# Local scores on two row halves of the TensorE array, first loads split and reordered, steps reordered

### Which function is being tuned?

```python
def reference(x, ...):                       # x: (2, 1024, 128)
    xn = layernorm(x)
    # branch 1: multi-query attention over all 1024 rows, 8 heads of 64, one k and one v
    a = layer_norm(xn) * g
    q, k, v = l2norm(a @ Wq) * 4, l2norm(k_of(a @ Wkv)) * 4, v_of(a @ Wkv)
    s = layer_norm((softmax(q @ k.T) @ v) @ Wout) * out_g
    # branch 2: two layers of local attention and a gated MLP
    y = xn
    for l in range(2):
        h = shift_token(y)                   # half of the features come from the row before
        q, k, v = split(h @ wqkv[l])         # 8 heads of 64
        q, k = rotary_xpos(l2norm(q) * qs, l2norm(k) * ks)
        # window of 64 rows, each looks at its own window and the one before, masked
        y = y + local_attention(8 * q, k, v) @ wo[l]
        h = layer_norm(shift_token(y)) * lg + lb
        a, gate = split(h @ w1[l] + b1)
        y = y + (a * gelu(gate)) @ w2[l] + b2
    return x + s * silu(y)
```

### What does the change do?

- Queries are kept as transposed, without zeros (`qT` in place of `qz`), with one copy. A score matmul takes the 64 partitions of one head (64 rows of the array). A `scores` step is now a whole tile, 5 steps in place of 10; the heads in partitions 0 to 63 (even) go to PSUM bank 0, those in 64 to 127 (odd) to bank 1, and from there on `maximum` to `take` go by even and odd heads. The rows of `wo` are permuted on the host to match, and waits and buffer numbers follow.
- In the projections of the first tile and of the special unit the piece of 64 output partitions is cut into two of 32.
- The load of layer 0's `wqkv` is split into three, that of `rope` into two, and the list of loads has another order.
- The memset of `qz` goes.
- SCHEDULE has the same kinds of steps in another order.

```diff
@@ -11,49 +11,48 @@
-    fill.2 fill.1 xstats.0 xstats.1 xroot.0 xroot.1 xnorm.0 turnx.0 lanes.0 early.0 project.0 nroot.0 xnorm.1
-    square.0 raw.0 acopy.0 project.1 turnx.1 raw.1 table.0 lengths.0 sine.0 sine.1 root.0 xstats.2 lanes.1
-    square.1 projectv.0 lengths.1 acopy.1 cosine.0 cosine.1 early.1 project.2 rotate.0 rotate.1 keep.0 q.0
-    project.3 square.2 qsq.0 root.1 norm.0 square.3 qlen.0 table.1 norm.1 raw.2 T.0 project.4 xroot.2 T.1
-    copyqk.0 cosine.2 lengths.2 lengths.3 scores.0 raw.3 xnorm.2 copyqk.1 sine.2 projectv.1 keep.1 qroot.0
-    maximum.0 aturn.2 acopy.2 exp.0 qunit.0 scores.1 maximum.1 sine.3 nroot.1 cosine.3 weights.0 root.2 fill.3
-    root.3 rotate.2 kv.0 raw.4 rotate.3 exp.1 weights.1 ksq.0 probs.0 klen.0 fill.4 kvals.0 qT.0 square.4
-    qTcopy.0 project.5 probs.1 table.2 copyprobs.0 q.1 copyprobs.1 raw.5 kroot.0 square.5 norm.2 norm.3
...
+    xstats.0 xroot.0 xnorm.0 xstats.1 turnx.0 early.0 lanes.0 fill.2 fill.1 project.0 raw.0 square.0 xroot.1
+    xnorm.1 turnx.1 project.1 projectv.0 nroot.0 table.0 lengths.0 sine.0 raw.1 sine.1 early.1 lanes.1
+    square.1 xstats.2 acopy.0 project.2 keep.0 lengths.1 cosine.0 root.0 root.1 cosine.1 projectv.1 square.2
+    acopy.1 project.3 xroot.2 raw.2 square.3 project.4 table.1 rotate.0 rotate.1 norm.0 T.0 norm.1 lengths.2
+    lengths.3 T.1 keep.1 root.2 copyqk.0 q.0 copyqk.1 raw.3 sine.2 root.3 scores.0 xnorm.2 aturn.2 cosine.2
+    fill.3 maximum.0 maximum.1 nroot.1 qsq.0 acopy.2 rotate.2 fill.4 exp.0 exp.1 square.4 cosine.3 norm.2 kv.0
+    ksq.0 project.5 qlen.0 weights.0 weights.1 sine.3 klen.0 kroot.0 lengths.4 probs.0 rotate.3 norm.3 probs.1
+    copyprobs.0 copyprobs.1 values.0 take.0 values.1 take.1 kvals.0 T.2 T.3 copyqk.2 copyqk.3 table.2 raw.4
...
@@ -205,7 +204,7 @@
         rn = sb("rn", [P, 2, HEADS])
         rot = sb("rot", [P, 2, half])
         rqk = sb("rqk", [P, 2, half])
-        qz = sb("qz", [P, 2, LATER, P])
+        qT = sb("qT", [P, 2, PAIRS, P])
         kT = sb("kT", [P, VALUES, PAIRS, P + HALF])
         v_own = sb("v_own", [P, VALUES, HEADS, DH])
         v_mix = sb("v_mix", [P, VALUES, HEADS, DH])
@@ -244,7 +243,7 @@
 
         arrived = {}
         for name in ("x_front", "x_own", "x_others", "ident", "shifts", "masks", "identh", "vec", "rope0", "rope1", "scales0", "scales1", "wq", "wkv", "wout",
-                     "wqkv0", "wqkv1", "wo0", "wo1", "w1", "w2"):
+                     "wqk0_first", "wqk0_second", "wv0", "rope00", "wqkv1", "wo0", "wo1", "w1", "w2"):
             arrived[name] = sem("arrived_" + name)
         out_written = sem("out_written")
         cleared = sem("cleared")
@@ -346,14 +345,6 @@
             if count > 0:
                 eng.wait_ge(counter, count)
 
-        def attended(w):
-
-            return w + 1 if w < ROW_UNIT else w
-
-        def before(w):
-
-            return attended(w - 2 if w - 2 != ROW_UNIT else w - 4)
-
         def tile_of(w):
 
             l, f, _ = UNITS[w]
@@ -362,6 +353,18 @@
         def output_of(n):
 
             return n if n < TILES else n - 1
+
+        def tile_at(v):
+
+            return v // 2 if v // 2 < TILES else v // 2 + 1
+
+        def head_of(v, i):
+
+            return 2 * i + v % 2
+
+        def taken_before(u):
+
+            return (2 * TILES if u == ROW_UNIT else 2 * output_of(tile_of(u))) - 1 + u % 2
 
 
         TURNS = ((0, 0, FRONT * P), (0, FRONT * P, OWN * P), (1, 0, 2 * P), (1, 2 * P, P))
@@ -421,11 +424,14 @@
             xw = WINDOW_TILES * P
             for dst, src, name in (
                 (x_in[:, 0:FRONT, :], x[0:FRONT * P, :].rearrange("(t p) d -> p t d", p=P), "x_front"),
+                (consts[:, 0:SHIFTS], consts_in[:, 0:SHIFTS], "ident"),
+                (wqkv_sb[:, 0, 0:INNER], wqkv[:, 0, 0:INNER], "wqk0_first"),
                 (x_in[:, FRONT:WINDOW_TILES, :], x[FRONT * P:xw, :].rearrange("(t p) d -> p t d", p=P), "x_own"),
-                (consts[:, 0:SHIFTS], consts_in[:, 0:SHIFTS], "ident"),
-                (wqkv_sb[:, 0, :], wqkv[:, 0, :], "wqkv0"),
                 (qk_scale[:, 0], scales_in[:, 0], "scales0"),
-                (rope[:, 0:TILES], rope_in[:, 0:TILES], "rope0"),
+                (rope[:, 0], rope_in[:, 0], "rope00"),
+                (wqkv_sb[:, 0, INNER:2 * INNER], wqkv[:, 0, INNER:2 * INNER], "wqk0_second"),
+                (wqkv_sb[:, 0, 2 * INNER:QKV], wqkv[:, 0, 2 * INNER:QKV], "wv0"),
+                (rope[:, 1:TILES], rope_in[:, 1:TILES], "rope0"),
                 (x_in[:, WINDOW_TILES:SLOTS, :], x[xw:, :].rearrange("(t p) d -> p t d", p=P), "x_others"),
                 (vec[:, :], vec_in, "vec"),
                 (wkv_sb[:, :], wkv, "wkv"),
@@ -461,7 +467,6 @@
             pool.memset(hT[:, :, 0:1], 0.0)
             pool.memset(kT[:, 0, :, P:P + HALF], 0.0)
             pool.memset(v_mix[:, 0, :, :], 0.0)
-            pool.memset(qz[:, :, :, :], 0.0)
             pool.memset(row_q[:, :, :], 0.0)
             pool.memset(row_pr[:, :], 0.0)
             pool.memset(ones[:, :], 1.0)
@@ -512,7 +517,7 @@
 
                     l, f = u // TILES, u % TILES
                     pool.wait_ge(arrived[("scales0", "scales1")[l]], 16)
-                    pool.wait_ge(arrived["rope1" if l and f == 0 else "rope0"], 16)
+                    pool.wait_ge(arrived[("rope1" if l else "rope00") if f == 0 else "rope0"], 16)
                     pool.tensor_tensor(table[:, l, f], rope[:, f if f else l * TILES], qk_scale[:, l, 1 if f == 0 else 0],
                                        ALU.mult).then_inc(table_scaled, 1)
                 elif kind == "add" and u % SLOTS < POOL_SLOTS:
@@ -627,30 +632,29 @@
 
                             act.activation(kT[:, 0, pairs, P + HALF - EXTRA:P + HALF], q_ps[:, :, 0:EXTRA], ACT.Copy)
 
-                        need(act, f_scores, before(u))
-                        act.activation(qz[0:HALF, u % 2, 0:LATER:2, :], q_ps[0:HALF], ACT.Copy)
-                        act.activation(qz[HALF:P, u % 2, 1:LATER:2, :], q_ps[HALF:P], ACT.Copy)
+                        o = output_of(n)
+                        need(act, f_scores, o - 1)
+                        act.activation(qT[:, o % 2, pairs, :], q_ps, ACT.Copy)
                     if n + 1 < VALUES:
                         act.activation(kT[:, n + 1, pairs, P:P + HALF], k_ps[:, :, HALF:P], ACT.Copy)
                     act.activation(kT[:, n, pairs, 0:P], k_ps, ACT.Copy).then_inc(f_qkT, 1)
                 elif kind == "exp":
-                    act.wait_ge(f_less_max, attended(u))
-                    need(act, f_weightsT_psum, before(u))
+                    act.wait_ge(f_less_max, u + 1)
+                    need(act, f_weightsT_psum, u - 1)
                     for h in range(LATER):
                         cols = slice(h * P, (h + 1) * P)
                         final = act.activation(pr[:, u % 2, cols], psY[:, u % 2, cols], ACT.Exp, bias=less[:, u % 2, h:h + 1],
                                                accum_out=weight_sum[:, u % 2, h:h + 1])
                     final.then_inc(f_exps, 1)
                 elif kind == "copyprobs":
-                    act.wait_ge(f_weightsT_psum, attended(u))
-                    need(act, f_products, before(u))
+                    act.wait_ge(f_weightsT_psum, u + 1)
+                    need(act, f_products, u - 1)
                     act.activation(prT[:, u % 2, :, :], psY[:, u % 2, :], ACT.Copy).then_inc(f_weightsT, 1)
                 elif kind == "take":
-                    n, s = tile_of(u), UNITS[u][2]
-                    act.wait_ge(f_products, attended(u))
-                    need(act, f_linear, output_of(n) - 1)
-                    act.activation(oT[:, output_of(n) % 2, s * 2:s * 2 + 2, :], psY[:, u % 2, 0:2 * P],
-                                   ACT.Copy).then_inc(f_taken, 1)
+                    o, r = u // 2, u % 2
+                    act.wait_ge(f_products, u + 1)
+                    need(act, f_linear, o - 1)
+                    act.activation(oT[:, o % 2, r * 2:r * 2 + 2, :], psY[:, r, 0:2 * P], ACT.Copy).then_inc(f_taken, 1)
                 elif kind == "rowexp":
                     act.wait_ge(r_less, 1)
                     act.activation(row_pr[:, HALF - 1:P], psY[0:HEADS, 0, HALF - 1:P], ACT.Exp,
@@ -832,13 +836,13 @@
                     DVE.tensor_tensor(t, t, rn[:, u % 2, :].unsqueeze(2).to_broadcast([P, HEADS, DH]),
                                       ALU.mult).then_inc(f_unit, 1)
                 elif kind == "maximum":
-                    dve.wait_ge(f_scores, attended(u))
-                    need(dve, f_exps, before(u))
+                    dve.wait_ge(f_scores, u // 2 + 1)
+                    need(dve, f_exps, u - 1)
                     DVE.tensor_reduce(less[:, u % 2, :], heads(psY[:, u % 2, :], LATER), AX.X, ALU.max,
                                       negate=True).then_inc(f_less_max, 1)
                 elif kind == "weights":
 
-                    dve.wait_ge(f_exps, attended(u))
```

(96 more changed lines are left out.)

### What did one profiled run look like?

The page is one execution under the profiler, slowest core; times in us unless marked ns, Lnnn a source line. Parts: engine busy times, 40 slices in busy tenths (PEclk is TensorE's granted clock), DMA queues, the critical chain, the costliest instruction groups (busy, mean ns, idle before and its releaser), DMA issues.

```text
span 141.9 us, 3000 instructions; the slowest of 8 cores (136.7 to 141.9 us)
## 1 busy us (share of the span) xinstructions
PE 124.3 (88%) x996; PEld 76.6 (54%) x998; DVE 99.2 (70%) x224; ACT 94.6 (67%) x252; POOL 88.1 (62%) x94
## 2 busy tenths in 40 slices
PE   6809988999919999999899898999999999899860
PEld 2201233585517777666534575574767767657550
DVE  2530799999594877691765988558989778467663
ACT  4000778697855898978838937688989379962710
POOL 6442599999969054982066989972972484286010
PEclk9965899999995999999999999999999999999999
DMA  4899999330000003000000000203000000000000
GB/s 81 145 224 251 337 290 292 99 78 3 2 0 5 0 0 74 5 0 0 0 0 5 2 0 7 62 12 74 5 18 18 0 5 0 2 0 14 9 0 21
DMA packets 4847, 7.58 MB, mean 53 GB/s; under 512 B 672, under 2 KB 2720, under 8 KB 4832
## 3 DMA queue, kind: packets, MB, share of 16 engines
q1 hardware_dynamic: 4832, 7.39, 20.4%
HBM read 5.82 MB, written 0.13 MB: 42 GB/s over the span
## 4 chain that ended last, share of the span: by engine, by line
PE 33%; POOL 28%; issue 15%; DVE 8%; ACT 7%; DMA 6%; SPq 1%; POOLq 1%; ACTq 0%; DVEq 0%
POOL rot L535 7%; POOL pool_sum L527 6%; DMA wqkv_sb<-in_wqkv 6%; POOL rn L497 5%; PE psY L1095 5%; PE psV L991 5%; PE psS L976 3%; POOL q_rn L497 2%; POOL table L516 2%; PE psX L1051 2%; ACT pr L641 2%; PE psZ L1072 2%; PE psX L1193 2%; ACT p L584 2%; POOL frs L497 2%
## 5 line engine op out<-in xcount | busy, mean ns | idle before, releaser
L527 POOL TENSOR_TENSOR pool_sum<-pool_sum,p 128x512 f32<-128x512 f32 x16 | 21.2, 1324 | 4.5 <-ACT p L584 2.8
L497 POOL TENSOR_TENSOR rn<-ss,neg_half 128x8 f32<-128x8 f32 x11 | 19.8, 1810 | 6.7 <-DVE ss L817 6.6
L535 POOL TENSOR_TENSOR rot<-raw,table 128x256 f32<-128x256 f32 x22 | 18.2, 847 | 7.6 <-ACT raw L599 7.4
L584 ACT ACTIVATE p<-psS 128x512 f32<-128x512 f32 x32 | 18.3, 613 | 4.6 <-PE psS L976 2.5
L976 PE MATMUL psS<-qT,kT 128*128 128x512 f16 x64 | 17.9, 380 | 0.2 <-ACT p L584 0.2
L641 ACT ACTIVATE pr<-psY,less 128x128 f32<-128x128 f32 x40 | 14.1, 379 | 4.2 <-DVE less L837 4.2
L991 PE MATMUL psV<-p,a_values 128*64 128x256 f32 x128 | 14.9, 383 | 0.0
L816 DVE TENSOR_REDUCE ss<-sq 128x8 f32<-128x512 f32 x11 | 7.4, 674 | 7.1 <-ACT sq L604 7.1
L604 ACT ACTIVATE sq<-psX 128x512 f32<-128x512 f32 x11 | 6.8, 620 | 7.6 <-PE psX L1054 7.0
L1095 PE MATMUL psY<-kT,qz 128*64 128x128 f32 x80 | 11.7, 293 | 0.0
L1096 PE MATMUL psY<-kT,qz 128*64 128x128 f32 x80 | 11.7, 293 | 0.0
(11 more groups left out here) (183 smaller groups left out, 308.5 us busy)
## 6 DMA issues: line engine op xcount, KB each, us to landing
wqkv_sb<-in_wqkv SPq DMA_DIRECT2D x2, 768.0 KB, 9.8
v_mix<-v_own SPq DMA_DIRECT2D x11, 128.0 KB, 2.3
w_sb<-in_w SPq DMA_DIRECT2D x1, 682.0 KB, 8.8
qk_scale<-in_scales SPq DMA_DIRECT2D x2, 256.0 KB, 7.9
wo_sb<-in_wo SPq DMA_DIRECT2D x2, 256.0 KB, 9.3
rope<-in_rope SPq DMA_DIRECT2D x1, 384.0 KB, 9.8
w_sb<-in_w SPq DMA_DIRECT2D x1, 384.0 KB, 9.8
x_in<-in_x SPq DMA_DIRECT2D x2, 128.0 KB, 3.0
```

The lines of the kernel that those rows point to most:

```text
L497: pool.tensor_tensor(dst, src, neg_half[:, 0:src.shape[1]], ALU.pow).then_inc(roots_done, 1)
L527: pool.tensor_tensor(pool_sum[:, :], before_it, p32[:, u % RING, :], ALU.add).then_inc(a_pool_added, 1)
L535: final = pool.tensor_tensor(dst[:, :, :, a:a + hd], src[:, :, :, c:c + hd], sines[:, :, :, a:a + hd], ALU.mult)
L584: act.activation(p32[:, u % RING, :], psS[:, u % 2, :], ACT.Exp, scale=ATT_SCALE).then_inc(a_exps, 1)
```

### What were the times without the change?

| what | value |
|---|---|
| time, median of 3 runs | 144.01 us (143.71 to 144.41) |
| profiled execution: its time, span of its slowest core | 143.67 us, 141.9 us |
| spans of the eight cores | 136.7 to 141.9 us |
| busy of the span | PE 124.3 us (88%), DVE 99.2 (70%), ACT 94.6 (67%), POOL 88.1 (62%) |
| PE weight loads | 76.6 us (54%) |
| HBM read | 5.82 MB |

### What was expected?

It took a weight load to bound the head and TensorE's own work the rest. From 144.0 us it took 3.5 (head), 2 (scores) and 1 (copies), giving 137.5 us, between 133.8 and 141.2 us.

### Faster or slower?

Faster: a run takes 6.2% less time than it did.

The changed kernel took 135.27 us (median of 4 runs; the kernel before 143.86 us beside it). The ratio is 0.9382, with a 95% interval from 0.9333 to 0.9432: 8.9 us of 144.0 us (8.2 to 9.6). Runs in which one die ran at a lower clock, or that took over 1.5% more than the fastest of their kernel, are left out of every ratio here.

The account below looks back on a forecast made before the run.

Parts of the forecast that it names:

- What bounds the kernel: Claimed a weight load bounds the head and TensorE's own work from about 15 us, with short waits on GpSimd and VectorE.
- Half of the saved scores reach the end: Score matmuls, four at once: about 0.9 us saved for each of five tiles, 4 us, of which 2 us reach the end.
- Copies are worth 1 us: Two padded query copies of 0.38 us become one: 10 times 0.38 us off ScalarE, some 1 us on the path.
- The head: projection at 7.7 us, 3.5 us won: First projection starts at about 7.7 us, not 10.54, and takes about 2 us, not 3.85; 3.5 us reach the end.
- The way to the other side: Joined scores steps cost TensorE 1.5 to 2 us of unfilled waiting per tile: about 145.5 us; chance of slower 0.07.

### Why was the prediction right in its range, and what it mis-sized?

The prediction was 137.5 us, between 133.8 and 141.2 us; 135.1 us were measured (ratio 0.9382 of 144.0 us). The main cause is that the local scores got cheaper: their matmuls run on both row halves of the array at once, and the transposed queries are copied once in place of twice. TensorE's busy time fell from 124.3 to 117.2 us, and twenty query copies became ten. With the queries padded again, and all else as in the new kernel but for the loads, the time rose by 6.1 us, from 136.0 to 142.1 us: that is the largest single piece of the 8.9 us. The gain is had in full only with the new order of steps: with the old one the kernel took 139.7 us, 4.6 us more. The number was near because the three terms of the sum were wrong in both directions, the head too large and the copies and the scores too small, and because the order had no term; that is luck in part.

- **What bounds the kernel.** It named TensorE's own work, with a load at the head. For the new kernel that is right: TensorE is 68% of the chain that ended last, and 0.49 us more of scores in a tile of the second layer came out as 0.49 us more at the end. For the kernel before it is half right: TensorE was 33% of that chain and GpSimd 28%, and the waits were not all short, as TensorE stood 3.0 us for the keys of the other branch.
- **Half of the saved scores reach the end.** It gave TensorE 4 us less and let 2 us count. The saved start slots are 4.4 us (five tiles, 8 steps of 0.11 us), so the size was right, though the pace that it took, 0.04 us per record from another step, was too slow: here 32 records start within 0.83 us, four by four. Halving it was wrong: letting the row halves overlap only in part, with 2.4 us more of TensorE's time, cost 2.8 us. The Trainium skill, in "TensorEngine Tiling (Array Packing)", section "Available Configurations", lists 64x64 as four independent tiles of the array; the four starts within 0.02 us agree.
- **Copies are worth 1 us.** This term was too small. It took 3.8 us off ScalarE and let 1 us count, without saying which copies. With the copy in two instructions again and nothing else changed the kernel took 138.7 us, 3.6 us more; in the traces 2.2 to 2.6 us of that lie behind the first copy, and the rest ahead of it, where nothing was changed. ScalarE's share of the span (68%) says little here: since a scores step now takes both halves of the heads, the copies of two units stand ahead of it, and TensorE waited 1.56 us in place of 0.58 us for the first one. In the second layer the same extra copies cost 0.1 us.
- **The head: projection at 7.7 us, 3.5 us won.** This term was too large. The step that failed is the start. It came at 9.61 us, as the rows of the second half land at 7.87 us in place of 4.93 us and VectorE takes their statistics before the last part of the projection's input. The other half was right: the projection took 2.0 us in place of 3.85 us. Of the 2.8 us by which its result is read earlier, 1.85 us are left at the first copy behind the transposes (1.0 us on the median core). Where the gain comes from was put wrongly too. The new loads are worth 0.9 us in the new order, and in the kernel before, alone, they cost 1.3 us. With the piece of 64 undivided again the kernel took 138.7 us, 3.6 us more; 1.3 us of that are seen at the head and 1.0 us at the special unit, which the prediction did not count.
- **The way to the other side.** It feared that the joined scores step would make TensorE wait in a way that the order could not fill. That waiting is real: with the steps in the old order the kernel took 139.7 us, TensorE with the same 117.0 us of work but 21.0 us idle, where the new order has 16.4 us and the kernel before had 17.6 us. The new order fills it, and the prediction gave the order no term of its own, where it is worth 4.6 us beside the rest.

The pieces are not a sum. Put back one at a time from the new kernel, padding (measured with the old loads), order, wide pieces and loads cost 6.1, 4.6, 3.6 and 0.9 us, 15 us together, for 8.9 us gained: the pieces depend on each other. The new order and the narrow pieces without the cheaper queries gave 1.9 us, the cheaper queries and the narrow pieces without the new order 3.9 us. What the new order does with all else as before was not tried.

### What carries over to other kernels?

When a step is joined over two units, the work of both stands ahead of it. Look stage by stage which of it is on the path, however idle its engine looks on the page: here six extra copies in the first layer cost about their full time and four in the second next to nothing. Matmuls on a part of the array paid here when their neighbours in program order filled the other parts (1.03 us for a tile's scores against 1.52 us, 2.0 us for a projection against 3.3 us), so try to cut a wide piece to match the narrow ones beside it. A load moved forward moves another back: look for the in-order engine that stands at the second one before it serves the first, and test loads and order together.
